# Attention units: value products in blocks of four key tiles, a fourth place for masked scores, output projections in the ring of turned halves

### What is the reference?

```python
def _L0_gnn_ref(neuron_states, adjacency, Wq, Wk, Wv):
    q = jnp.einsum('bnd,ed->bne', neuron_states, Wq)
    k = jnp.einsum('bnd,ed->bne', neuron_states, Wk)
    v = jnp.einsum('bnd,ed->bne', neuron_states, Wv)
    rel = jnp.einsum('bnd,bmd->bnm', q, k)
    rel = adjacency.T[None, :, :] * rel
    rel = rel / jnp.linalg.norm(rel, axis=2, keepdims=True)
    return jnp.einsum('bnm,bmd->bnd', rel, v)

def _L1_gnn_ref(x, adj, Wq, bq, Wk, bk, Wv, bv, Wo, bo):   # H = 8 heads of HD = 32
    q = (x @ Wq + bq).reshape(b, n, H, HD)
    k = (x @ Wk + bk).reshape(b, n, H, HD)
    v = (x @ Wv + bv).reshape(b, n, H, HD)
    scores = jnp.einsum('bqhd,bkhd->bhqk', q, k) / jnp.sqrt(jnp.float32(HD))
    scores = scores + (1.0 - adj)[None, None, :, :] * -1000000000.0
    attn = jax.nn.softmax(scores, axis=-1)
    out = jnp.einsum('bhqk,bkhd->bqhd', attn, v).reshape(b, n, d)
    return out @ Wo + bo

x = _layernorm(x + _L0_gnn_ref(x, adj, ...), axis=-1)
x = _layernorm(x + _L1_gnn_ref(x, adj, ...), axis=-1)
```

### What does the change do?

Value products of a group run in two blocks of four key tiles (after units 3 and 7; in the last group after units 1 and 3, and its own first half after units 5 and 6). A fourth place for masked scores lies in the upper half of `xs`; scores and masking run one unit further ahead, exponentials up to three units ahead. Output projections 0 and 1 and all turned halves and row sums share the ring of banks 4, 5 and 7 to the end. In groups 1 to 6 ScalarE copies half `b` of unit 7 in place of unit 3, and VectorE's group output comes ahead of the copy.

```diff
@@ -50,13 +50,14 @@
 LAST = GROUPS - 1
 
 OUT_TILES = ((0, 2), (2, 4), (4, 6), (6, 7), (7, 8))
-OUT_BANK = (COLS, COLS, SUMS, 3, 4)
-
-HALF_BANK = (COLS, 2)
-HALF_SUMS = (0, 1)
+OUT_BANK = {2: SUMS, 3: 3, 4: 4}
+
+HALF_BANK = (0, 2)
+HALF_SUMS = (1, COLS)
 
 PARTS = 3
-NRING = 3
+NR_OWN = 3
+NRING = 4
 ADJ = 2
 PAIRS = T // 2
 SQ = 4
@@ -123,14 +124,29 @@
     return 3 if g == LAST else 4
 
 
+def project_at(g):
+
+    return {LAST - 1: 1, LAST: 2}.get(g)
+
+
+def exp_ahead(u):
+
+    g, r = divmod(u, UPG)
+    return (2, 2, 3, 3, 3, 2, 2, 3)[r] if 1 <= g < LAST else 2
+
+
 def turn_jobs():
 
     jobs, banks = [], []
     for u in range(UNITS):
         g, r = divmod(u, UPG)
-        new = [("a", u), ("b", u)] + ([("r", g - 1)] if g >= 1 and r == rowsums_at(g) else [])
+        new = [("a", u), ("b", u)]
+        if r == project_at(g):
+            new.append(("o", g - LAST + 1))
+        if g >= 1 and r == rowsums_at(g):
+            new.append(("r", g - 1))
         for job in new:
-            banks.append({"a": 4, "b": 5, "r": COLS}[job[0]] if g >= LAST - 1 else (4, 5, COLS)[len(jobs) % 3])
+            banks.append((4, 5, COLS)[len(jobs) % 3])
             jobs.append(job)
     return jobs, banks
 
@@ -150,10 +166,15 @@
     return TURNS[earlier[-1]] if earlier else None
 
 
+def out_bank(n):
+
+    return OUT_BANK[n] if n in OUT_BANK else turn_bank(("o", n))
+
+
 def act_copies_second(u):
 
     g, r = divmod(u, UPG)
-    return r == HPG - 1
+    return r == (UPG - 1 if 1 <= g < LAST else HPG - 1)
 
 
 def seconds_before(u):
@@ -231,8 +252,8 @@
 
 
         pt, nr, rel, xT, v0l, k1, G, _, x1Tb, _, w1in = overlay(
-            2 * HPG * T * GQ + NRING * N,
-            [("pt", [P, 2, HPG, T, GQ], F32), ("nr", [P, NRING, N], F32)],
+            2 * HPG * T * GQ + NR_OWN * N,
+            [("pt", [P, 2, HPG, T, GQ], F32), ("nr", [P, NR_OWN, N], F32)],
             [("rel", [P, 2, T, HALF], F32R),
              ("xT", [P, 2, C, N], F32R),
              ("v0l", [P, T, D], F32R),
@@ -242,6 +263,8 @@
             [("before_x1Tb", [P, 2 * T * HALF], F32), ("x1Tb", [P, 2, C, HALF], F32R)],
 
             [("before_k1", [P, 2 * T * HALF + 2 * C * N + T * D], F32), ("w1in", [P, 3, C, D], F32)])
+
+        nr_tiles = [nr[:, i] for i in range(NR_OWN)] + [xs[:, TH:].rearrange("p t d -> p (t d)")]
 
         stats = sb("stats", [P, T, 6])
         nsq = sb("nsq", [P, T])
@@ -766,6 +789,8 @@
 
                 if job is None:
                     wait_drained(("v1", 1, 1))
+                elif job[0] == "o":
+                    pe.wait_ge(wo_drained, 1 + job[1] + 1)
                 elif job[0] != "b":
                     pe.wait_ge(pt_a if job[0] == "a" else rT_ready, 1 + job[1] + 1)
                 elif act_copies_second(job[1]):
@@ -781,7 +806,7 @@
                     for i in range(TH):
                         t = k * TH + i
                         last = nc.tensor.transpose(PS[:, turn_bank((half, u)), i * P:(i + 1) * P],
-                                                   nr[:, u % NRING, t * P:(t + 1) * P], ident[:])
+                                                   nr_tiles[u % NRING][:, t * P:(t + 1) * P], ident[:])
                     last.then_inc(turned, 1)
 
             def outputs(g, t):
@@ -806,10 +831,7 @@
                     units = LAST * UPG + (qi + 1) * HPG
                     if t == 0:
                         pe.wait_ge(pt_a, 1 + units)
-                        if qi:
-                            pe.wait_ge(masked, UNITS)
-                        else:
-                            pe.wait_ge(rT_ready, 1 + LAST)
+                        pe.wait_ge(masked, UNITS if qi else UNITS - 1)
                     if t in (0, TH):
                         wait_second_copies(units)
                     for j in range(HPG):
@@ -822,10 +844,7 @@
             def turn_rowsums(g):
 
                 pe.wait_ge(rexp_ready, g + 1)
-                if g < LAST - 2:
-                    wait_copied(turned_before(("r", g)))
-                else:
-                    pe.wait_ge(rT_ready, 1 + g)
+                wait_copied(turned_before(("r", g)))
                 for qi in range(QT):
                     last = nc.tensor.transpose(PS[:, turn_bank(("r", g)), qi * P:(qi + 1) * P],
                                                rexp[:, qi].rearrange("p j d -> p (j d)"), ident[:])
@@ -835,6 +854,7 @@
 
                 if qi:
                     pe.wait_ge(rexp_last, 1)
+                    wait_copied([job for job, at in zip(TURNS, TURN_BANKS) if at == HALF_SUMS[qi]][-1])
                 else:
                     pe.wait_ge(rexp_ready, LAST + 1)
                     pe.wait_ge(masked, UNITS)
@@ -846,11 +866,12 @@
                 whole = n < 3
                 if n == 0:
                     pe.wait_ge(wo_cut, 2)
-                    wait_copied([job for job, at in zip(TURNS, TURN_BANKS) if at == COLS and job != ("r", LAST - 2) and job != ("r", LAST - 1)][-1])
+                if n < 2:
+                    wait_copied(turned_before(("o", n)))
 
                 pe.wait_ge(o_cut, GROUPS // 2 + n + 1 if whole else GROUPS // 2)
                 for i, t in enumerate(range(*OUT_TILES[n])):
-                    to, rows = PS[:, OUT_BANK[n], i * D:(i + 1) * D], slice(t * P, (t + 1) * P)
+                    to, rows = PS[:, out_bank(n), i * D:(i + 1) * D], slice(t * P, (t + 1) * P)
                     for c in range(C):
                         if whole or c < C - 1:
                             last = three_passes(to, lambda r: (o_low if r else qlo.bitcast(F32R))[:, c, rows],
@@ -869,29 +890,28 @@
             score(1)
             project_qk(1, (2,))
             score(2)
+            score(3)
             for u in range(UNITS):
                 g, r = divmod(u, UPG)
                 turn(u)
                 if u == 0:
                     wait_drained(("qk", 1, 2))
                     project_qk(1, (3,))
-                if g == LAST - 1 and r == 1 or g == LAST and r == 2:
+                if r == project_at(g):
                     project_out(g - LAST + 1)
 
-                if u + 3 < UNITS:
-                    score(u + 3)
+                if u + 4 < UNITS:
+                    score(u + 4)
                 if g >= 1 and r == rowsums_at(g):
-                    if g >= LAST - 1:
-
-                        pe.wait_ge(wo_drained, 1 + g - LAST + 2)
                     turn_rowsums(g - 1)
-                if 1 <= g < LAST and r % 2 == 1:
-                    for t in range(r - 1, r + 1):
+                if 1 <= g < LAST and r % TH == TH - 1:
+                    for t in range(r - TH + 1, r + 1):
                         outputs(g - 1, t)
-                if g == LAST:
-                    for t in ((0, 1), (2, 3), (4,), (5,), (6, 7), (), (), ())[r]:
+                if g == LAST and r in (1, 3):
+                    for t in range(2 * r - 2, 2 * r + 2):
                         outputs(g - 1, t)
-                    last_outputs(0, ((), (), (), (), (), (0, 1), (2, 3, 4), (5, 6, 7))[r])
+                if g == LAST and r in (5, 6):
+                    last_outputs(0, range((r - 5) * TH, (r - 4) * TH))
 
             project_out(2)
             turn_last_rowsums(0)
@@ -1011,7 +1031,7 @@
             def exps(u):
 
                 act.wait_ge(masked, u + 1)
-                act.activation(nr[:, u % NRING], nr[:, u % NRING], ACT.Exp, bias=least[:, u:u + 1],
+                act.activation(nr_tiles[u % NRING], nr_tiles[u % NRING], ACT.Exp, bias=least[:, u:u + 1],
                                scale=-1.0, accum_out=rowsum[:, u:u + 1]).then_inc(probs, 1)
 
             def rowsums_out(g):
@@ -1029,6 +1049,7 @@
             exps(0)
             high_qk(1, (2,))
             exps(1)
+            next_exp = 2
             for u in range(UNITS):
                 g, r = divmod(u, UPG)
                 _, _, _, qi, j = unit(u)
@@ -1045,13 +1066,17 @@
                 act.activation(pt[:, g % 2, j, 0:TH, qi * P:(qi + 1) * P],
                                PS[:, turn_bank(("a", u))].rearrange("p (t q) -> p t q", q=P), ACT.Copy).then_inc(pt_a, 1)
                 if act_copies_second(u):
+                    for n in range(next_exp, min(u + 3, UNITS)):
+                        exps(n)
+                    next_exp = max(next_exp, min(u + 3, UNITS))
                     act.wait_ge(turned_b, u + 1)
                     act.activation(pt[:, g % 2, j, TH:T, qi * P:(qi + 1) * P],
                                    PS[:, turn_bank(("b", u))].rearrange("p (t q) -> p t q", q=P), ACT.Copy).then_inc(pt_b_act, 1)
                 if u == 0:
                     high_qk(1, (3,))
-                if u + 2 < UNITS:
-                    exps(u + 2)
+                for n in range(next_exp, min(u + exp_ahead(u) + 1, UNITS)):
+                    exps(n)
+                next_exp = max(next_exp, min(u + exp_ahead(u) + 1, UNITS))
             for qi in range(QT):
                 last_rowsums_out(qi)
 
@@ -1228,7 +1253,7 @@
```

(15 more changed lines are left out.)

### What did one profiled run look like?

One profiled execution on the slowest core, in us unless ns is written; L12 is line 12 of the kernel. 1 busy time (PEld: TensorE's weight loads), 2 busy tenths in 40 slices (PEclk: granted clock), 3 DMA queues, 4 the chain that ended last, 5 costly groups with the idle time before them and its releaser, 6 DMA issues.

```text
span 228.8 us, 4795 instructions; the slowest of 8 cores (227.1 to 228.8 us)
## 1 busy us (share of the span) xinstructions
PE 220.3 (96%) x1808; PEld 173.8 (76%) x1808; DVE 174.3 (76%) x320; ACT 160.7 (70%) x283; POOL 69.6 (30%) x89
## 2 busy tenths in 40 slices
PE   7999999999999999899999999999999999999991
PEld 7988889988899887666767676767677677666780
DVE  0376983679544677999899889898998879986864
ACT  2364868069370527999989989989989869876610
POOL 8100781048602630015031031220310400570352
PEclk9999999999999999999999999999999999999997
DMA  6998960000024443951010010110110200010012
GB/s 135 291 314 270 317 143 6 0 0 3 0 67 98 102 116 79 206 133 51 8 48 23 20 46 9 33 37 3 46 27 10 52 9 0 3 46 3 3 46 92
DMA packets 14213, 16.55 MB, mean 72 GB/s; under 512 B 2928, under 2 KB 10608, under 8 KB 14192
## 3 DMA queue, kind: packets, MB, share of 16 engines
q1 hardware_dynamic: 13680, 15.61, 25.1%
q10 hardware_dynamic: 512, 0.66, 1.4%
HBM read 8.39 MB, written 1.05 MB: 41 GB/s over the span
## 4 chain that ended last, share of the span: by engine, by line
PE 78%; SPq 7%; ACT 6%; DVE 3%; POOL 3%; issue 1%; DMA 1%; POOLq 0%; DVEq 0%
PE PS L783 25%; PE PS L589 14%; PE PS L797 12%; PE PS L754 12%; SPq L380 4%; SPq L395 4%; PE PS L637 3%; PE PS L621 2%; PE PS L597 2%; PE PS L817 2%; POOL QO L494 2%; ACT nr L1014 2%; PE PS L704 1%; ACT rel L957 1%; ACT sq L961 1%
## 5 line engine op out<-in xcount | busy, mean ns | idle before, releaser
L1231 DVE CUSTOM_DVE_ANT_0 nr<-PS,negmask 128x1024 f32<-128x1024 f32 x64 | 77.8, 1217 | 2.8 <-PE PS L754 1.2
L1014 ACT ACTIVATE nr<-nr,least 128x1024 f32<-128x1024 f32 x64 | 73.6, 1149 | 6.6 <-DVE least L1231 5.9
L783 PEld LDWEIGHTS PS<-ident,nr 128*128 128x128 f32 x512 | 56.1, 141 | 21.3 <-issue 12.8
L783 PE MATMUL PS<-ident,nr 128*128 128x128 f32 x512 | 69.4, 278 | 1.4 <-ACT nr L1014 0.9
L1316 DVE COPY pt<-PS 128x512 f32<-128x512 f32 x56 | 38.6, 689 | 9.8 <-PE PS L783 9.5
L1045 ACT ACTIVATE pt<-PS 128x512 f32<-128x512 f32 x64 | 38.0, 594 | 10.8 <-PE PS L783 10.7
L754 PE MATMUL PS<-KS,QS 128*128 128x512 f32 x128 | 45.1, 433 | 0.3 <-DMA KS<-k 0.3
L523 POOL TENSOR_TENSOR rrow<-rowsum,minus 128x8 f32<-128x8 f32 (+1 forms) x8 | 12.5, 1563 | 76.6 <-ACT nr L1014 76.6
L797 PE MATMUL PS<-pt,vs 128*32 128x256 f32 x448 | 30.2, 385 | 0.0
L589 PE MATMUL PS<-v0h,rel 128*128 128x256 f32 x128 | 23.8, 284 | 0.0
L797 PEld LDWEIGHTS PS<-pt,vs 128*32 128x32 f32 x448 | 11.6, 109 | 15.0 <-issue 10.0
(11 more groups left out here) (106 smaller groups left out, 265.2 us busy)
## 6 DMA issues: line engine op xcount, KB each, us to landing
negmask<-in_adj SPq DMA_DIRECT2D x4, 1024.0 KB, 11.7
KS<-k SPq DMA_DIRECT2D x16, 128.0 KB
QS<-QO SPq DMA_DIRECT2D x48, 32.0 KB, 1.9
KS<-k SPq DMA_DIRECT2D x22, 64.0 KB, 2.0
xs<-in_x SPq DMA_DIRECT2D x1, 1024.0 KB, 16.6
xTin<-in_xT SPq DMA_DIRECT2D x3, 256.0 KB, 9.6
QS<-qlo SPq DMA_DIRECT2D x24, 32.0 KB, 1.8
out<-x SPq DMA_DIRECT2D x3, 256.0 KB, 2.3
```

What stands on the lines that cost most here:

```text
L783: last = nc.tensor.transpose(PS[:, turn_bank((half, u)), i * P:(i + 1) * P], nr[:, u % NRING, t * P:(t + 1) * P], ident[:])
L1014: act.activation(nr[:, u % NRING], nr[:, u % NRING], ACT.Exp, bias=least[:, u:u + 1], scale=-1.0, accum_out=rowsum[:, u:u + 1]).then_inc(p ...
L1231: v.tensor_tensor_reduce(out=nr[:, u % NRING], in0=PS[:, k:k + 2].rearrange("p k n -> p (k n)"), in1=negmask[:, q0 // P + qi], scale=1.0, ...
```

### How fast was the old version?

| | before |
|---|---|
| time, median of 3 runs (lowest to highest) | 230.96 us (230.76 to 248.22) |
| time of the profiled execution | 230.99 us |
| its span | 228.8 us (cores 227.1 to 228.8) |
| PE busy | 220.3 us, 96% |
| PE weight loads busy | 173.8 us, 76% |
| DVE (VectorE) busy | 174.3 us, 76% |
| ACT (ScalarE) busy | 160.7 us, 70% |
| POOL (GpSimd) busy | 69.6 us, 30% |
| mean DMA rate | 72 GB/s |
| chain that ended last | PE 78%, SPq 7%, ACT 6% |

### What did the forecast say?

The prediction took TensorE's order of work as the limit, with VectorE and ScalarE close behind. Merged blocks save 3.4 us, bunching costs 0.4, ring effects cancel: 3.0 us saved, giving 228.0 us, range 225.2 to 231.2.

### What happened to the run time?

The kernel now needs 1.5% less time.

| | before | after |
|---|---|---|
| undisturbed executions | 230.55 to 230.96 us | 226.92 and 227.78 us |
| ratio, 95% interval | | 0.985 (0.980 to 0.990) |
| span of the cores in the profiled execution | 227.1 to 228.8 us | 223.7 to 224.9 us (six undisturbed cores) |
| TensorE's and VectorE's busy time, core 0 | 220.3 and 174.3 us | 215.6 and 173.0 us |

The median of all six executions after is 244.56 us, since in four of them some cores ran at a mean granted clock of about 0.87, as in half of the executions of before; all that follows compares undisturbed executions and cores. A ratio of 0.985 on 230.76 us is a gain of 3.4 us. The views here are of core 0.

A forecast was written before the change was run, and what follows sets the result against it.

The forecast's parts named there:

- the merges: Value products, groups 1 to last: joining two blocks saves an estimated 0.2 us; 16 times, some 3.4 us in all.
- the two effects of the ring put at nothing: Last two groups: removed waits like 0.47 us for a VectorE copy offset waiting for the first output projection's bank.
- the 0.4 us taken off for bunching: Four attention units in a bunch outpace VectorE's average; the fourth score place carries most of it, 0.4 us is deducted.
- TensorE's order of work is the limit, and no product is removed: The 64 attention units: TensorE hardly waits, two units with one block of 16 take 3.83 us; all products stay.
- A block of 32 value-product instructions takes 1.9 us: Value products: a block of 32 keeps TensorE away from attention units for about 1.9 us.
- The fixed part of a block: Value products: blocks of 16 and 8 take 1.00 and 0.57 us, leaving 0.14 us independent of size.
- the switch from scores into a block: TensorE going from scores to value products: about 0.09 us more saved each time two blocks become one.
- The strongest way to the other side: Only two raw-score banks: transposes and scores wait for VectorE, 0.5 us in each of 14 blocks; about 235 us.

### Why was the prediction right in its direction and off in its steps?

The time fell by 3.4 us, about as far as forecast (3.0), but the sum came near by luck, as errors in both directions cancelled: the merges were worth 1.1 us more than forecast, the two effects of the ring put at nothing cost about 0.8 us, and the 0.4 us taken off for bunching was not lost.

**The main cause.** Each merge of two blocks of value products takes 0.28 us out of TensorE's own order of work, and in the middle groups TensorE never waits for exponentials while it does so, because ScalarE and VectorE run far enough ahead. This takes a group from 15.55 to 14.97 us, two merges each. Both halves are needed: with the large blocks put into the old kernel alone, a group took 15.80 us and the kernel was 0.8% slower; with the fourth place, the earlier masking and the ring but small blocks and ScalarE's old order, a group took 15.55 us and the kernel 230.70 us, 0.3% less than before; with all of the change but exponentials only two units ahead, 15.32 us and 229.02 us, 1.0% less.

**TensorE's order of work is the limit, and no product is removed: right.** The middle groups ran without waits of TensorE for another engine before and after, and the time of a group is the sum of TensorE's own pieces.

**A block of 32 value-product instructions takes 1.9 us: right.** It took 1.87. The fixed part of a block, read from the sizes 8 and 16 (0.57 and 1.00 us) as 0.14 us, held at twice the size. The rows say "issue" 0.41 us behind each block, and to count that as the price of a block would have tripled it. But the prediction's reason for setting it aside, that most of it grows with the block, is not what the rows show: it is 0.41 us behind blocks of 8, 16 and 32 alike.

**A merge saves 0.2 us, 16 merges 3.4 us: too small.** Measured 0.28 to 0.29 in the middle groups. The block's own part, 0.14 forecast and 0.13 measured, was right; the switch from scores into a block, put at 0.09 us with no row behind it, was worth 0.15 once the faster unit behind a block (0.17) is set against the 0.32 that an entry costs. The prediction's own sum does not close either: 0.14 and 0.09 are 0.23 for a merge and 3.7 us for 16, and 16 times the 0.2 that it wrote are 3.2. The Trainium skill says in TensorEngine Tiling (Array Packing), section Key Properties, that a change of tiling mode drains TensorE. The traces fit that, with weight loads of 128x32 next to loads of 128x128: the idle loading at a change follows the instructions ahead of it and not the size of the block. Ahead of a block it is 0.36 us behind scores of 512 columns and 0.17 us behind transposes of 128; behind a block it is 0.41 us after products of 256 columns and 0.20 us after the half-width ones of 128. Timeline of the kernel before, core 0 (L783 the transposes, L817 a half-width block):

```profile
212.73 0.86 PEld L783 LDWEIGHTS PS<-ident,nr 128*128 128x128 f32 x8 [0.41 <-issue]
213.75 0.38 PEld L817 LDWEIGHTS PS<-pt,vs 128*32 128x32 f32 x16 [0.17 <-issue]
214.33 0.86 PEld L783 LDWEIGHTS PS<-ident,nr 128*128 128x128 f32 x8 [0.20 <-issue]
```

**The ring's gain and the projection's stay in it cancel: wrong in this kernel, by about 0.8 us.** The prediction set the waits that a ring to the end removes against the wait for the projection's bank and put the two together at nothing. With small blocks that is about what happens: with the ring and the depth but the old blocks and ScalarE's old order, the stretch with the first output projection lost 0.72 us and the two stretches behind it gained 0.64. With large blocks the wait also swallows most of what the merges there save: the stretch took 18.35 us with the small blocks and 18.20 with all of the change. It should have fallen from 17.63 to 17.05 us by its two merges and rose to 18.20, 1.15 too long, while the two stretches behind it fell by 1.75 us where five merges would give 1.40. The projection held its bank until a residual addition that VectorE ran only after one more masking and copy, and the transposes waited 1.41 us for it. With that addition two VectorE instructions sooner the stretch took 16.60 us and the kernel 225.7 us, so the wait had cost 1.6. Those 16.60 us are 0.45 less than the merges alone account for; that this is the ring's gain there is a reckoning and was not tested by itself.

**The fourth place carries most of the bunching, take 0.4 us off: the 0.4 is wrong, the first half is open.** Nothing was lost to bunching, since the middle groups show no wait. The place was not enough for that: with four places and exponentials only two units ahead, the fourth unit of each bunch waited 0.33 us and a group took 0.35 us longer. The prediction did not weigh ScalarE's order at all, and that same order with small blocks was harmful (16.50 us for a group). Of the 0.83 us between a group of the large blocks alone (15.80 us) and one of the whole change (14.97 us), 0.35 belongs to the exponentials three units ahead; how much of the other 0.48 is the place's was not separated.

**The strongest way to the other side (TensorE waits in every bunch, 235 us): the mechanism exists, in a kernel that was not this one.** Large blocks in the kernel before did wait, 0.82 us in one bunch of each group and 0.33 in the other, and ended at 232.7 us. What TensorE waited for there was the exponentials, the one of 0.82 us behind a late masking; no wait for one of the two banks of raw scores, which the prediction named as the cause, shows in the middle groups.

Counted again on core 3, whose span fell by 3.6 us: 16 merges at 0.28 would be 4.5 us. The first of them lies ahead of the first row sums, and of its 0.28 only 0.09 shows, which is within what that part differs by from core to core; the stretch with the projection gives 1.1 less than its merges, and the stretches behind it 0.35 more. What exactly makes up those 0.35 is open.

### What carries over to other kernels?

Read the price of a block from blocks of different sizes, start to next start, and not from the idle time beside one. When an engine's own work is grouped, its partners must deliver in bunches: look at which of them is late for the last unit of the bunch, and change the run-ahead and the grouping together, since here neither paid alone. When a buffer joins a shared ring, find who frees it and where that stands in the freeing engine's order; one instruction two places too late cost 1.6 us here.

### What did the runs show that was not expected?

A run-ahead can harm. With blocks half as large on the same four places, ScalarE's changed order (exponentials up to three units ahead, one of them ahead of the extra copy, that copy at unit 7) made a group 16.50 us long, and the old order 15.55 us, although the engines had the same instructions to do. Which part of that order does the harm was not separated. And a unit of transposes and scores is not of one length: its scores load 0.82 to 0.83 us after its transposes right behind a block of value products, and up to 1.00 us after them behind a score (0.87 to 0.92 us in the units next to the row sums), in the middle groups of the kernels before and after.
